# Cross-attention with a semantic bias: another queue for the maxima, and another order at the end

## The edit

The DMA of the maxima is issued by ScalarE, behind its copy, and no longer by SyncE behind `regroup(i-1, 1)`. The maxima of heads 0 to 15 are split into parts behind step 7, those of heads 16 to 19 at the end. In iteration 8 the second half of the projection of pair 6 and its output move to step 6, and the store goes ahead of `regroup(7, 1)`. Pair 7 is projected block by block of channels for all four query tiles, in four banks, each block as soon as it has its hidden states; its output is stored tile by tile.

```
-            def maxima_rows(p):
-                need(sp, mT_done, p + 1)
-                sp.dma_start(qpack[p % 2][R_MAX:R_ALL, :, :], mT_sb[:, :]).then_inc(d_mrow, 16)
...
+            def store(p):
+                if p < PAIRS - 1:
+                    need(sp, o_done, TILES * (p + 1))
+                    sp.dma_start(out[p], xr_sb).then_inc(d_out, 16)
+                    return
+                for t in range(2):
+                    for u in range(2):
+                        need(sp, o_done, TILES * p + 2 * t + u + 1)
+                        sp.dma_start(out[p, :, 2 * u + t], xr_sb[:, 2 * u + t, :]).then_inc(d_out, 16)
...
                     need(sp, st_mm, 20 * (i - 1))
+                    need(sp, sq_mm, UNITS * i)
                     pack_queries(i, 2, range(0, 3))
...
+                if fin and i == PAIRS:
+                    store(i - 2)
                 if old:
                     regroup(i - 1, 1)
-                if cur:
-                    maxima_rows(i)
-                if fin:
-                    need(sp, o_done, TILES * (i - 1))
-                    sp.dma_start(out[i - 2], xr_sb).then_inc(d_out, 16)
+                if fin and i != PAIRS:
+                    store(i - 2)
...
+            def project_last(p):
+                need(pe, d_wout, 16)
+                need(pe, o_done, TILES * p)
+                for kb in range(5):
+                    if kb % 2 == 0:
+                        need(pe, hs_done, 3 * p + kb // 2 + 1)
+                    for t in range(2):
+                        for u in range(2):
+                            half = slice(64 * u, 64 * (u + 1))
+                            mm = pe.matmul((PJ, SQ)[t][u][:, 0:C], hs[p % 2][half, kb, P * t:P * (t + 1)], wout_sb[half, kb, :],
+                                           start=(kb == 0), stop=(kb == 4))
+                            if kb == 4:
+                                mm.then_inc(o_mm, 1)
...
-                    if fin and s == 4:
+                    if fin and old and s == 4:
                         project(i - 2, 0)
+                    if i == PAIRS and s == 6:
+                        project(i - 2, 1)
...
                 if cur:
                     maxima_T(i)
-                if fin:
+                if fin and cur:
                     project(i - 2, 1)
+                elif fin and not old:
+                    project_last(i - 2)
...
                 act.activation(mT_sb[:, :], SQ[0].bitcast(BF16)[0:4 * H, 0:Q2], ACT.Copy).then_inc(mT_done, 1)
+                act.wait_ge(mT_done, p + 1)
+                need(act, st_mm, 20 * (p - 1))
+                act.dma_start(qpack[p % 2][R_MAX:R_ALL, :, :], mT_sb[:, :]).then_inc(d_mrow, 16)
...
+            def split_maxima(p, last):
+                heads, units = (slice(16, H), UNITS) if last else (slice(0, 16), 8)
+                whole = m_neg[:, :, :, heads].rearrange("p k t h -> p t k h")
+                dve.wait_ge(sq_max, UNITS * p + units)
                 need(dve, mT_mm, p)
+                dve.tensor_copy(m_parts[:, :, 0, :, heads], whole).then_inc(m_hi, 1)
+                dve.wait_ge(m_hi, 2 * p + 1 + last)
+                dve.tensor_tensor(m_parts[:, :, 1, :, heads], whole, m_parts[:, :, 0, :, heads], ALU.subtract).then_inc(m_split, 1)
...
+                    if i == PAIRS and s == 6:
+                        output(i - 2, 1)
                     if cur:
                         row_max(i, s)
+                    if cur and s == 7:
+                        split_maxima(i, 0)
...
                 if cur:
-                    split_maxima(i)
+                    split_maxima(i, 1)
                 if old:
                     normalise(i - 1, 3)
-                if fin:
+                if fin and i != PAIRS:
                     output(i - 2, 1)
```

More of the change, by code:

```diff
@@ L301, in iteration @@
                     pack_queries(i + 1, 1)
+                if fin and i == PAIRS:
+                    store(i - 2)
                 if old:
                     regroup(i - 1, 1)
-                if cur:
-                    maxima_rows(i)
-                if fin:
-                    need(sp, o_done, TILES * (i - 1))
-                    sp.dma_start(out[i - 2], xr_sb).then_inc(d_out, 16)
+                if fin and i != PAIRS:
+                    store(i - 2)
             for i in range(PAIRS + 2):
                 iteration(i)
-            sp.wait_ge(d_out, 16 * PAIRS)
+            sp.wait_ge(d_out, 16 * (PAIRS - 1 + TILES))
         @block.tensor
@@ L469, in maxima_T @@
             def maxima_T(p):
-                need(pe, m_split, p + 1)
+                need(pe, m_split, 2 * p + 2)
                 for t in range(TILES):
@@ L855, in row_max @@
                 if r == 0:
-                    need(dve, m_split, p)
+                    need(dve, m_split, 2 * p)
                 b = SQ2[:, :].rearrange("p (j h t) -> p j h t", j=2, t=LH)
@@ L864, in row_max @@
                 done.then_inc(sq_max, 1)
-            def split_maxima(p):
-                whole = m_neg[:, :, :, :].rearrange("p k t h -> p t k h")
-                dve.wait_ge(sq_max, UNITS * (p + 1))
+            def split_maxima(p, last):
+                heads, units = (slice(16, H), UNITS) if last else (slice(0, 16), 8)
+                whole = m_neg[:, :, :, heads].rearrange("p k t h -> p t k h")
+                dve.wait_ge(sq_max, UNITS * p + units)
                 need(dve, mT_mm, p)
-                dve.tensor_copy(m_parts[:, :, 0], whole).then_inc(m_hi, 1)
-                dve.wait_ge(m_hi, p + 1)
-                dve.tensor_tensor(m_parts[:, :, 1], whole, m_parts[:, :, 0], ALU.subtract).then_inc(m_split, 1)
+                dve.tensor_copy(m_parts[:, :, 0, :, heads], whole).then_inc(m_hi, 1)
+                dve.wait_ge(m_hi, 2 * p + 1 + last)
+                dve.tensor_tensor(m_parts[:, :, 1, :, heads], whole, m_parts[:, :, 0, :, heads], ALU.subtract).then_inc(m_split, 1)
             def normalise(p, m):
@@ L884, in output @@
                     tile = 2 * u + t
+                    b = SQ[u] if p == PAIRS - 1 and t == 1 else PJ[u]
                     dve.wait_ge(xb_done, TILES * p + tile + 1)
                     dve.wait_ge(o_mm, TILES * p + 2 * t + u + 1)
-                    dve.tensor_tensor(xr_sb[:, tile, :], PJ[u][:, 0:C], xr_sb[:, tile, :], ALU.add).then_inc(o_done, 1)
+                    dve.tensor_tensor(xr_sb[:, tile, :], b[:, 0:C], xr_sb[:, tile, :], ALU.add).then_inc(o_done, 1)
             dve.memset(sempack[2][:, :], 0.0).then_inc(warm, 1)
```

## The program it belongs to

```
q = x @ Wq;  k, v = text @ Wk, text @ Wv;  ip_k, ip_v = ip @ Wk_ip, ip @ Wv_ip
text_out = softmax(q_h k_h^T * scale) v_h
text_probs = softmax(q k^T * scale)                 # over all channels
sem = ((text_probs @ text) @ ip^T) * scale
ip_out = (softmax(q_h ip_k_h^T * scale + 0.5 * sem) * spatial_mask) ip_v_h
out = (text_out + ip_out) @ Wout + bout + x
```

## Where the time went without the edit

| | before |
|---|---|
| time, median of 3 | 470.71 us |
| the profiled execution: time | 473.91 us |
| the profiled execution: span in the trace | 472.1 us |
| mean granted TensorE clock | 0.957 |
| TensorE matmul busy (PE) | 422.1 us, 89% |
| ScalarE busy (ACT) | 202.0 us, 43% |
| VectorE busy (DVE) | 192.2 us, 41% |
| GpSimd busy (POOL) | 125.1 us, 26% |
| packets of SyncE's queue q1, share of 16 DMA engines | 49.5% |
| packets of ScalarE's queue q10, share of 16 DMA engines | 16.1% |
| chain that ended last, largest shares | PE 78%, issue 6%, DVE 4%, ACT 4%, ACTq 4% |

### One profiled run, no edit

How to read it: one execution, slowest core, us unless ns; L and a number is a source line. 1 busy time by engine, 2 the same in 40 slices (tenths; PEclk the granted TensorE clock), 3 DMA queues, 4 the chain that set the end, 5 groups by cost and what they waited for, 6 DMA issues and landing times.

```text
span 472.1 us, 10696 instructions
## 1 busy us (share of the span) xinstructions
PE 422.1 (89%) x4328; PEld 266.8 (57%) x4328; DVE 192.2 (41%) x341; ACT 202.0 (43%) x373; POOL 125.1 (26%) x131
## 2 busy tenths in 40 slices
PE   7799999999799869989999999799889959889855
PEld 3789697775366346546654664455456526544333
DVE  0223342223255336735654654367336623631111
ACT  2314432222357435635554464457335714553710
POOL 0404331000100362118034411623070314224232
PEclk9989999999799989999999999999979998997979
DMA  8999693543618953994798399629944993242141
GB/s 306 340 210 118 154 134 65 179 159 122 153 26 165 186 119 71 217 192 125 114 234 190 90 207 166 200 71 219 192 121 83 163 206 86 68 155 70 46 178 56
DMA packets 65108, 70.28 MB, mean 149 GB/s; under 512 B 26962, under 2 KB 53234, under 8 KB 64922
## 3 DMA queue, kind: packets, MB, share of 16 engines
q1 hardware_dynamic: 48740, 47.61, 49.5%
q10 hardware_dynamic: 16320, 22.00, 16.1%
HBM read 25.01 MB, written 10.16 MB: 74 GB/s over the span
## 4 chain that ended last, share of the span: by engine, by line
PE 78%; issue 6%; DVE 4%; ACT 4%; ACTq 4%; DMA 2%; POOL 1%; DVEq 0%; SPq 0%
PE PJ L542 10%; PE SQ L461 8%; PE NZ L505 8%; PE ST L488 7%; PE NU L520 6%; PE PJ L326 5%; PE ST L492 5%; PE NU L403 4%; PE NZ L403 4%; PE PJ L418 3%; PE PJ L341 3%; PE ST L360 3%; PE SQ L465 2%; PE PJ L331 2%; ACT space L720 2%
## 5 line engine op out<-in xcount | busy, mean ns | idle before, releaser
L863 DVE TENSOR_REDUCE m_neg<-SQ 128x8 f32<-128x616 f32 (+1 forms) x160 | 97.5, 651 | 91.5 <-PE SQ L465 91.5
L720 ACT ACTIVATE space<-ST 120x512 f32<-120x512 f32 x160 | 86.7, 594 | 71.5 <-PE ST L492 71.0
L965 POOL TENSOR_TENSOR space<-space,mask_sb 128x512 f32<-128x512 f32 (+1 forms) x24 | 26.2, 1091 | 214.3 <-DMA space<-space 214.3
L488 PE MATMUL ST<-qpack,kpack 101*128 101x256 bf16 x320 | 52.3, 287 | 22.8 <-issue 19.5
L461 PEld LDWEIGHTS SQ<-kpack,qpack 96*128 96x128 bf16 x640 | 42.4, 99 | 30.7 <-issue 23.0
L461 PE MATMUL SQ<-kpack,qpack 96*128 96x120 bf16 x640 | 55.6, 221 | 1.9 <-DVE m_neg L863 1.8
L542 PE MATMUL PJ<-wout_sb,space 64*128 64x320 f32 x320 | 49.0, 451 | 6.7 <-POOL space L968 5.5
L488 PEld LDWEIGHTS ST<-qpack,kpack 101*128 101x128 bf16 x320 | 29.1, 101 | 34.8 <-issue 26.3
L505 PE MATMUL NZ<-space,cfs 120*32 120x256 f32 x640 | 43.7, 391 | 0.7 <-ACT space L720 0.7
L520 PE MATMUL NU<-space,v_sb 120*32 120x256 f32 x640 | 42.7, 385 | 0.0
L542 PEld LDWEIGHTS PJ<-wout_sb,space 64*128 64x128 f32 x320 | 30.8, 193 | 20.1 <-POOL space L968 6.0
(11 more groups left out here) (68 smaller groups left out, 490.2 us busy)
## 6 DMA issues: line engine op xcount, KB each, us to landing
qpack<-q SPq DMA_DIRECT2D x96, 128.0 KB, 5.5
space<-space SPq DMA_DIRECT2D x32, 256.0 KB, 5.8
kpack<-kp SPq DMA_DIRECT2D x96, 60.0 KB, 3.6
xT_sb<-xT ACTq DMA_DIRECT2D x7, 768.0 KB, 6.8
space<-xr SPq DMA_DIRECT2D x8, 640.0 KB, 4.2
out<-space SPq DMA_DIRECT2D x8, 640.0 KB, 8.4
v_sb<-vt_d ACTq DMA_DIRECT2D x16, 192.5 KB
qpack<-q SPq DMA_DIRECT2D x96, 32.0 KB, 4.5
```

What stands on the lines that cost most here:

```text
L488: pe.matmul(ST[u][:, S * j:S * (j + 1)], kflat[p % 2][:, at:at + P], qpack[p % 2][:, h, S * u:S * (u + 1)], start=(j == 0), stop=False, sk ...
L720: act.activation(pt[s % 4][u], ST[u][0:TOK, :], ACT.Exp).then_inc(exped, 1)
L863: done = dve.tensor_reduce(there, b[:, :, :, t0:t1], AX_X, ALU.max, negate=True)
```

## Measured

The edit cost 0.62% of the run time.

The changed kernel takes 475.14 us (median of 20 runs, 469.01 to 481.32), the kernel before, run beside it, 471.99 us (20 runs, 465.38 to 478.16). The ratio is 1.0062 with a 95% interval of 1.0034 to 1.0091: slower by 0.6%. The profiled execution of the changed kernel took 475.06 us, its span is 473.2 us.

A forecast was written before the change was run, and what follows sets the result against it. TensorE was taken to set the pace, busy for 89% of the span. Seams 9 to 10 us, split maxima 1 and end 4.5 to 5 made about 15 of 470.7 us: 456.0 us, range 449.0 to 464.0.

The forecast's parts named there:

- Step 1: Seams: maxima issued by ScalarE leave about 2.5 us earlier, shortening TensorE's wait before column logits; 9 to 10 us.
- Step 2: Seams with text logits: TensorE needs the lower query parts, so only about 0.5 us is free despite a 2.63 us wait.
- strongest way to the other side: Eight seams: early transfer delays GpSimd's mask and query parts 1 us or more, exps bare at end; 473 us, slower 0.03.
- Step 3: Kernel end: block-wise projection in four banks precedes the residual, and a quarter store is shorter; 4.5 to 5 us saved.
- Step 4: Before the transposes: splitting the maxima shortens the last two VectorE operations; 1 us.

## Looking back

### Why the prediction was wrong

**The main cause.** The prediction was 456.0 us, faster by about 15; the kernel became slower by 0.6%. Issuing the maxima from ScalarE puts 80 KB on a second DMA queue ahead of SyncE's regrouping, and delays the regrouping by 2.0 us in the mean of six seams (from its issue to GpSimd's mask 9.24 us before, 11.24 after; later in every one). GpSimd computes the lower query parts behind that mask, VectorE's last query remainder waits for the first of them, and TensorE's text logits need both. So the wait that TensorE lost before the columns (19.5 to 13.2 us in all) came back, larger, before the text logits (10.6 us). With the transfer put back on SyncE and everything else kept, the kernel took 467.68 us, ratio 0.9895 (0.9832 to 0.9957); with only that transfer moved (and a wait of SyncE that goes with it) in the kernel before, 478.05 us, ratio 1.0119 (1.0019 to 1.022).

**Step 1, that the transfer leaves earlier and the maxima land earlier: mis-sized.** For all seams 9 to 10 us were counted, about 5 of them in the seam at 377 us, where no text logits follow. There the wait before the columns fell by 1.8 us (5.68 to 3.91). In the mean of six seams the transfer left 2.3 us earlier against the transposes (1.3 us behind them instead of 3.6), and landed only 1.05 us earlier (11.32 instead of 12.37). The prediction took the 8 us from issue to use for a place in line behind the regrouping. But the DMA engines behind the queues were full in both kernels: in one seam their mean busy share is 1.07 over 8 us before, from 2 us behind the transposes (244.19 us) on, and 1.04 over 10 us in the changed kernel, from 2 us behind its transposes (246.87 us) on. The share is the last number but one; it can pass 1 because it adds up packets whose times overlap.

```profile
246.00:254.00 8.00, 8.00 (x57) 3.46 (x54) 2.24 (x4) 1.23 (x2) 0.42 (x1) 1.00 1.07 211
...
249.00:259.00 10.00, 9.54 (x74) 4.52 (x72) 3.84 (x7) 3.19 (x6) 0.00 (x0) 1.00 1.04 185
```

Here the transfer put on another queue was served at the cost of the regrouping, which came 2.0 us later. The Trainium skill, page "DMA: Bandwidth & Descriptors", section "Issuing engines are not separate DMA queues", says that DMAs of all issuing engines run on the same 16 engines and interleave, and that another issuer saves only issue time; the traces agree, and show that here it cost more than it saved.

**Step 2, that in the seams with text logits 0.5 us is free and the query parts come when they came: this is where the sum failed.** The prediction found GpSimd's second lower query part ending about 0.5 us before the text logits at 303.71 us, counted that as a gain for such seams, and let that end stand. Both halves were wrong. In that seam nothing was free: TensorE had already waited 0.51 us there. Its weight loads waited for VectorE's remainder, and that one for GpSimd:

```profile
302.60 0.43 DVE L816 SCALAR_TENSOR_TENSOR q_rest<-PJ,q 128x256 f32<-128x256 f32 x1 [3.46 <-POOL q L952]
...
303.68 1.75 PEld L418 LDWEIGHTS PJ<-kp,q 128*128 128x128 bf16 x48 [0.77 <-DVE q_rest L816]
```

And the end did not stay: the mask ahead of the query parts slipped by 2.0 us. What the trace of before held, and the sum did not use, is that those parts hang on the DMA whose neighbour was being moved: GpSimd's idle time before the mask was ended by the regrouping, 214.3 us of it in all. The prediction did name a slip of 1 us or more as its strongest way to the other side, priced it at 473 us, and gave a slower kernel 3 in 100. The slip is what happened; that the price lies near the measured time confirms less, since it included a loss at the end of the span, and the end gained.

**How much of the delay hangs on the transfer's shape.** The block of maxima goes to four partitions. Its semaphore shows one step 1.2 us after the issue and four when data lands; the query transfers to 16 partitions show 16. The same 80 KB in four transfers of ten landing steps delayed the mask by 0.7 us over before (9.90), in one of four steps by 2.0 (11.24), in two of two steps by 3.0 (12.23). The Trainium skill, page "DMA: Bandwidth & Descriptors", section "Why a DMA increments its semaphore by 16 and not by 1", explains such steps: a DMA uses as many engines, up to 16, as divide its slowest dimensions, and the sequencer writes the remainder of the 16 at once. The landing steps agree. No run here shows which engine carried which packet, but the regrouping's own landing steps, 32 for its two transfers, show where its delay sits (means of six seams, us from its first issue):

| maxima | 16th step | 28th step | last step |
|---|---|---|---|
| SyncE, behind the regrouping (before) | 7.38 | 8.18 | 9.18 |
| ScalarE, four transfers of ten steps | 7.68 | 8.97 | 9.83 |
| ScalarE, one transfer of four steps | 8.84 | 10.23 | 11.18 |
| ScalarE, two transfers of two steps | 8.19 | 9.89 | 12.16 |

With two steps the last four landings trail the 28th by 2.3 us (1.9 to 2.5 in each seam), where they trailed by 1.0 before; four is what two engines give in two transfers, so this fits two engines that are held up. With one transfer of four steps the delay is not confined to the eight landings that four engines would give: the 16th comes 1.5 us later already. So few engines fit the tail in the one case, but not the rest of the delay in either; what makes that is open. Nor were these runs alike in all else: three of the four ten-step transfers are also issued later.

**A cost that was not counted: the clock behind the new wait.** Where, in the changed kernel, TensorE waited 2.41 us for the text logits, they ran at half speed: 48 matmuls in 3.28 us, at a mean granted clock of 0.57 in the stretch, that is mostly the lower level of 1.2 GHz.

```profile
264.11 3.28 PE L425 MATMUL PJ<-kp,q 128*128 128x77 bf16 x48 [2.41 <-DVE q_rest L845]
```

```profile
264.00:268.00 4.00, 3.90 (x74) 3.75 (x75) 0.55 (x2) 0.84 (x2) 3.92 (x7) 0.57 0.30 113
```

In the kernel before, the same matmuls of that iteration took 1.86 us at a granted clock of 1.00, with no wait ahead of them.

```profile
259.40 1.86 PE L418 MATMUL PJ<-kp,q 128*128 128x77 bf16 x48
```

```profile
259.00:263.00 4.00, 4.00 (x92) 3.29 (x90) 2.22 (x5) 1.64 (x4) 2.08 (x3) 1.00 0.61 187
```

In the five seams with text logits behind a regrouping these 48 matmuls took 13.85 us in all instead of 9.29. So of the 10.2 us by which the six seams and the iterations between them grew, these waits give 3.6 (10.6 instead of 0.5 before the text logits, 11.8 instead of 18.3 before the columns), the slower text logits 4.6. Of the other 2.0 us, 1.6 are longer waits of the row logits for VectorE's maxima (2.8 instead of 1.2).

The clock part is not steady. With only the transfer moved in the kernel before, three of the five text logits ran at full speed (1.85 us) behind waits of 1.2, 2.2 and 2.5 us, and the same stretch grew by 4.6 us, all of it idle time of TensorE. And over their whole spans the kernel before and the changed one were granted the same clock (0.957 and 0.956): what was lost in the middle came back ahead of it and behind it.

**Step 3, the end: right.** Block-wise projection in four banks, the output tile by tile, was put at 4.5 to 5 us. From the start of the residual's additions to the end of the span it takes 6.2 us instead of 11.5, with the maxima on either engine: 5.3 us. From the last transposes to the end the profiled span lost 6.2 us with the whole change and 4.0 us with the maxima back on SyncE, at different clocks; the whole of the change without the moved transfer gains 1.05%, about 5 us. As forecast, the projection no longer comes behind the residual's four additions (3.31 us); these now set the end.

**Step 4, the split of the maxima, put at 1 us: neither confirmed nor refuted.** TensorE's wait for the split parts, ahead of the transposes, fell from 3.3 to 2.8 us in the changed kernel and to 1.9 with the transfer on SyncE, so by 0.5 and 1.4 us; the split was not run by itself.

### What to carry to other kernels

Before a transfer is moved to another queue, look at the DMA share of that stretch: here the engines were full, an earlier issue moved the delay to the transfer that it passed, and the question was who waits for that one. Follow the next two consumers behind a wait that is to be removed, not only the wait: look at whether the next has waited already, and for what, before calling its distance free; any slip of its own DMA is then a loss. A change of several parts is best timed with one part put back: here the other parts gained about 1%, and the moved transfer ate that and more.

### What was not expected of the hardware

The same 80 KB ahead of the same regrouping cost it 0.7, 2.0 or 3.0 us, with ten, four or two landing steps per transfer (six seams of one profiled execution each). With two steps much of the cost comes in the last four of the regrouping's 32 landings; with four steps it is spread over the later two thirds of them. And moving the issue 2.3 us ahead, to another queue, brought the landing forward by only 1.05 us.
